# Piecewise waits for exponentials and transfers, and a value product in two halves, in a fused attention and expert kernel

**Trace summary.** One profiled execution on the slowest core, in us unless ns is written; L12 is line 12 of the kernel. 1 busy time (PEld: TensorE's weight loads), 2 busy tenths in 40 slices (PEclk: granted clock), 3 DMA queues, 4 the chain that ended last, 5 costly groups with the idle time before them and its releaser, 6 DMA issues. The chain is left out here.

```text
span 6666.2 us, 134739 instructions
## 1 busy us (share of the span) xinstructions
PE 4465.3 (67%) x47638; PEld 2117.6 (32%) x47638; DVE 5699.4 (85%) x7938; ACT 4568.9 (69%) x4949; POOL 4509.1 (68%) x3196
## 2 busy tenths in 40 slices
PE   6736666666666666666666666666666655778999
PEld 3412222222222222222222222222222233454555
DVE  7589999999999999999999999999999955873222
ACT  3338888888888888888888888888888853331111
POOL 1248888888888888888888888888888843420000
PEclk9869989998988898889888998999888877989999
DMA  3147766777766777667666766776676640010000
GB/s 117 53 88 139 138 135 138 136 138 138 140 136 135 134 140 137 136 136 139 136 137 136 138 137 135 141 137 137 136 139 134 134 117 4 0 34 3 6 6 9
DMA packets 2231909, 735.19 MB, mean 110 GB/s; under 512 B 2175779, under 2 KB 2209412, under 8 KB 2225573
## 3 DMA queue, kind: packets, MB, share of 16 engines
q1 hardware_dynamic: 2196261, 576.08, 41.8%
q0 software_dynamic: 35456, 157.33, 13.0%
HBM read 168.97 MB, written 27.26 MB: 29 GB/s over the span
## 5 line engine op out<-in xcount | busy, mean ns | idle before, releaser
L793 DVE TENSOR_SCALAR_CACHE_REDUCE scores<-ring,step 128x2048 f32<-128x2048 f32 (+2 forms) x2560 | 4791.9, 1919 | 68.5 <-PE ring L723 51.0
L871 ACT ACTIVATE n_op<-scores,bias 128x2048 uint8<-128x2048 f32 x2048 | 4077.8, 1993 | 820.2 <-DVE m_rest L800 575.3
L675 POOL CAST nT<-pairs 128x2048 f16<-128x2048 uint8 x2048 | 3794.7, 1892 | 661.3 <-DMA pairs<-n_op 638.3
L723 PE MATMUL ring<-x_all,q_op 128*128 128x512 bf16 x8192 | 2453.5, 417 | 1832.7 <-DVE scores L793 1771.8
L723 PEld LDWEIGHTS ring<-x_all,q_op 128*128 128x128 bf16 x8192 | 631.1, 102 | 3335.4 <-DVE scores L793 2797.3
L734 PE MATMUL pO<-nT,v_op 128*32 128x128 f16 x32768 | 699.8, 253 | 11.7 <-POOL nT L675 11.7
L734 PEld LDWEIGHTS pO<-nT,v_op 128*32 128x32 f16 x32768 | 598.0, 114 | 303.5 <-issue 240.1
L871 ACT ACTIVATION_READ_ACCUMULATOR n_op<-scores,bias 128x1 f32 x2048 | 387.1, 189 | 0.0
L1626 DVE TENSOR_TENSOR h_up<-h_gate,pUp 128x512 f32<-128x512 f32 x112 | 77.0, 688 | 298.1 <-ACT h_gate L1615 298.1
L1615 ACT ACTIVATE h_gate<-pGt 128x512 f32<-128x512 f32 x112 | 66.9, 597 | 337.7 <-PE pWt L1589 337.6
L1216 POOL TENSOR_TENSOR k_bd<-kT,head_mask 128x512 f32<-128x512 f32 x128 | 129.4, 1043 | 167.9 <-ACT kT L1316 167.9
(11 more groups left out here) (192 smaller groups left out, 3084.1 us busy)
## 6 DMA issues: line engine op xcount, KB each, us to landing
x_all<-keys_transposed POOLq DMA_DIRECT2D x128, 768.0 KB, 8.4
v_st<-value_integers POOLq DMA_DIRECT2D x128, 256.0 KB, 3.5
pairs<-n_op SPq DMA_TRANSPOSE x2048, 2.8
keys_transposed<-kT_s POOLq DMA_DIRECT2D x32, 384.0 KB, 3.5
x_all<-in_x SPq DMA_DIRECT2D x2, 4096.0 KB, 15.2
cT<-in_ctx_T SPq DMA_DIRECT2D x32, 256.0 KB, 3.1
q_op<-queries_transposed POOLq DMA_DIRECT2D x384, 16.0 KB, 8.1
value_integers<-v_int SPq DMA_DIRECT2D x1, 4096.0 KB, 12.2
```

Of the source, the lines that this page charges most:

```text
L675: nc.gpsimd.tensor_copy(nT[par][:, j * EK:(j + 1) * EK, :].rearrange("p (a c) b -> p a c b", c=2), src).then_inc(s_un, 1)
L723: mm = nc.tensor.matmul(slot(t, j)[:, n * BANK:(n + 1) * BANK], q_op[b][:, t * P:(t + 1) * P], k_op[b][:, at + n * BANK:at + (n + 1) * BAN ...
L793: nc.vector.tensor_scalar(score[t % 2][:, at:at + width * BANK], slot(t, j)[:, 0:width * BANK], step[b][:, t:t + 1], None, ALU.mult, ALU.m ...
L871: nc.scalar.activation(n_op[par][:, j * EW:(j + 1) * EW], score[par][:, j * EW:(j + 1) * EW], ACT.Exp, bias=bias[par][:], scale=-1.0, accu ...
```

**Timings so far.**

| what | value |
|---|---|
| median of three runs | 6670.6 us (6667.96 to 6687.93) |
| the profiled execution | 6668.46 us, span 6666.2 us |
| mean granted TensorE clock | 0.896 of full speed |
| busy, whole span: DVE, ACT, POOL, PE | 85%, 69%, 68%, 67% |
| DVE copies of scores, line 793 | 2560, 4791.9 us busy |
| exponentials, line 871 | 2048, 4077.8 us busy, 820.2 us idle before them |
| casts, line 675 | 2048, 3794.7 us busy, 661.3 us idle before them |

**Reference program.**

```python
q = _fq_sym(q, axis=-1); k = _fq_sym(k, axis=-1); v = _fq_sym(v, axis=2)
attn = jnp.einsum('bhqd,bhkd->bhqk', q, k)
attn = jax.nn.softmax(attn.astype(jnp.float32), axis=-1)
attn = _fq_unsigned(attn, axis=-1)          # 255 steps of each row's largest
out = jnp.einsum('bhqk,bhkd->bhqd', attn, v)
```

**Change tried.** A transfer of a piece also waits until the piece of two units before has been cast. The first exponential of a unit no longer waits for all casts of two units before; each exponential waits for the transfer of its own piece of two units before. The value product runs as two halves of 32 key blocks, with the fifth chunk of scores (M4) between them; its wait for the four casts stands before the first half, its signal behind the second.

```diff
-        PE_STEPS = "M2 M3 AV M4 N0 N1 FOLD".split()
+        PE_STEPS = "M2 M3 AV0 M4 AV1 N0 N1 FOLD".split()
...
                         sp.wait_ge(s_eu, exped(u, j))
+                        if exists(u - 2):
+                            sp.sem_inc(s_go, 1)
+                            sp.wait_ge(s_un, exped(u - 2, j))
                         sp.sem_inc(s_go, 1)
...
-                def value_product(u, i, b, t):
-
-                    pe.wait_ge(s_un, (u + 1) * NE)
-                    if t == 0:
+                def value_product(u, i, b, t, half):
+
+                    if half == 0:
+                        pe.wait_ge(s_un, (u + 1) * NE)
+                    if half == 0 and t == 0:
                         pe.wait_ge(s_vo, i + 1)
                         ge(pe, s_fin, i)
-                    for n in range(KT):
+                    for n in range(half * KT // 2, (half + 1) * KT // 2):
                         mm = nc.tensor.matmul(pO[32 * (n % CG):32 * (n % CG) + 32, t, :], v_op[b][:, n, :],
                                               nT[t % 2][:, n, :], start=n < CG, stop=n >= KT - CG)
-                    mm.then_inc(s_av, 1)
+                    if half == 1:
+                        mm.then_inc(s_av, 1)
...
                     if j == 0:
                         act.wait_ge(s_b, u + 1)
-                        ge(act, s_un, (u - 1) * NE)
                         if t == 0:
                             ge(act, s_den, i - 1)
+                    if exists(u - 2):
+                        act.wait_ge(s_n[par][j], (u - par) * 8)
```

More of the change, by code:

```diff
@@ L755, in period @@
                                 scores(j, b, to)
-                        elif x == "AV":
+                        elif x[0] == "A":
                             if exists(u - 2):
                                 if t > 1:
-                                    value_product(u - 2, i, hp, t - 2)
+                                    value_product(u - 2, i, hp, t - 2, int(x[2]))
                                 else:
-                                    value_product(u - 2, i - 1, 1 - hp, t - 2 + TG)
+                                    value_product(u - 2, i - 1, 1 - hp, t - 2 + TG, int(x[2]))
                         elif t == 1 and exists(i - 1):
@@ L781, in _ @@
                 for t in range(TG - 2, TG):
-                    value_product(UNITS - TG + t, HEADS - 1, 1, t)
+                    for half in range(2):
+                        value_product(UNITS - TG + t, HEADS - 1, 1, t, half)
                 fold_groups(HEADS - 1)
```

**Outcome.** The kernel now needs 1.3% less time.

The changed kernel takes 6585.56 us, the median of four runs (6573.28 to 6597.23), against 6671.62 us for the kernel before. The ratio is 0.9866, with a 95% interval of 0.984 to 0.9892: 86 us are gained.

The account below looks back on a forecast made before the run. The prediction took VectorE to bound the attention stage. Gains of 11 us (exponentials), 14 (scores) and 15 (normalising's wait for the fold) summed to 40 us, giving 6630 us, range 6560 to 6700.

Parts of the forecast that it names:

- That VectorE bounds the stage and only its idle time can be won: Attention stage: VectorE is busy 776.19 of 800 us, so only its idle time, about 24 us or 3%, can be won.
- That a fifth of the wait for the fold would go: VectorE's normalising: a fifth of its 47.5 us wait for the fold goes as the later second half keeps clock up; 15 us.
- That scores come earlier, 14 us: Fifth chunk of scores starts half a product earlier; a third of VectorE's 26.7 us wait for scores goes, 14 us.
- That exponentials come earlier, 11 us: New waits remove ScalarE's wait for casts; all 7.1 us that VectorE waited for an exponential goes, 11 us over the stage.
- this copy would start later and that ScalarE's slack would take it up: ScalarE's copy of the products waits for the second half and starts later; ScalarE's slack should absorb it.
- That all folds might go slow, 6805 us: Moved half puts every group's fold at low clock: 136 us added, about 6805 us; slower by over 0.3% had chance 0.17.

**Why the prediction was right in direction and short in size.**

**The main cause.** The gain comes from the value product's two halves alone, and for the most part through one wait: VectorE, which sets the time of the attention stage, no longer waits for a fold (eight small matmuls that sum a group's products) at low clock before it normalises a group. That wait fell from 47.5 us to 0.7 us in 3200 us of the stage, and from 74.5 us to 0.7 over the whole of it. With the halves alone and the old waits the kernel took 6566.18 us (ratio 0.9832); with the new waits alone and the product whole it took 6680.28 us, where the kernel before took 6680.3 on that chip (ratio 1.0, 0.9984 to 1.0015).

**That VectorE bounds the stage and only its idle time can be won: right.** Its idle time per group of four units (a unit is one head of 128 queries) fell from 1.12 to 0.44 us. Over 128 groups that is 0.68 x 128 = 87 us, the size of the gain. The stage of the profiled execution became 102 us shorter (4985.4 to 4883.4 us); 10 of the remaining 15 us are slightly shorter copies of scores (4791.9 us busy before, 4782.2 after).

**That a fifth of the wait for the fold would go: the step that failed.** The forecast took a gain of 15 us from this wait, a fifth of it, as if the clock would stay up in some groups only. Nearly the whole wait went, 73.8 us over the stage (74.5 to 0.7). What the clock did is seen in three kernels. Before, 29 of 82 folds between 1600 and 4800 us took 1.72 or 1.73 us instead of 0.96. Two short stretches of that kernel, the first over a fast fold and the second over a slow one, have granted clocks of 1.00 and 0.50, the latter the level of 1.2 GHz (the clock is the third number from the end):

```profile
3136.00:3138.20 2.20, 1.82 (x14) 1.38 (x14) 2.20 (x6) 1.95 (x2) 2.20 (x2) 1.00 0.51 116
...
3174.90:3178.00 3.10, 3.10 (x13) 2.29 (x12) 1.54 (x5) 3.10 (x3) 3.10 (x3) 0.50 0.39 87
```

With the halves, none of 84 folds was slow. In the changed kernel the low level was found in the middle of a unit, where a fifth chunk of scores that took 1.03 instead of 0.60 us still came before VectorE asked for it. With the whole product behind the fifth chunk, no fold was slow either. In both orders, which leave work between the fifth chunk and the next unit's first, the low level kept away from the fold. The forecast had the mechanism, a fold at low clock that VectorE waits for; its size was wrong, since a wait which is all or nothing in a group went in nearly every group at once, and the fifth had no number behind it. The Trainium skill ("TensorE: Matmul & The Clock Gate", Part 1) says that TensorE's clock is gated between 1.2 and 2.4 GHz by how busy it has been of late; the two levels agree with this case's granted 0.50 and 1.00, and which of them a fold met went with the order of the work ahead of it.

**That scores come earlier, 14 us: about right in size, its cause in part open.** VectorE's wait for scores fell by 12.4 us in 3200, and by 20 us over the whole stage (51.0 to 31.0). At the fifth chunk, where the forecast had it, it fell from 8.7 to 1.7 us in 3200. But with only the normalising moved and the product whole, the wait for scores fell as far, from 26.7 to 13.6 us; how much of it the halves took away, and how much went with the slow folds, was not separated. With all of the product behind the fifth chunk, the wait for scores rose to 228.2 us in 3200, and the kernel took 6925.98 us.

**That exponentials come earlier, 11 us: wrong.** VectorE's wait for exponentials was 7.1 us and is 7.9. ScalarE's wait of 144.6 us for casts did vanish, but it lay beside the path: ScalarE now waits 131.5 us for the second half's products, and with the new waits alone, which removed the 144.6 us too, the time stayed as it was. The forecast that this copy would start later and that ScalarE's slack would take it up was right.

**That all folds might go slow, 6805 us: it did not happen.** The clock moved the other way. That a change of order on TensorE can lose more than was feared was shown by the whole product behind the fifth chunk: it lost 246 us, through late scores and not through the fold: the granted clock fell to 0.81, and VectorE waited behind every product that took 1.90 us at the low level, and behind none that took 1.1 to 1.2.

**What stays open.** Why the low level falls where it does in each order was not shown, only that it moves with the order. The change and the halves alone have stages of equal length but medians of 6585.56 and 6566.18 us. In the profiled executions, the change's attention stage starts 30 us later than that of the halves alone (447.2 against 416.7 us), after a stage of queries that neither touches; whether this explains the other runs was not seen.

**What to carry to other kernels.**

Where a small step of one engine gates the bounding engine, see what clock it meets, group by group: here a step that was slow in a third of the groups was a wait that went almost whole, by the order of work ahead of it or by asking for its result later (moving the normalising behind the next copy of scores, in the kernel before, took 6540.52 us, better than the change). Look, too, at what a block of matmuls takes at the low clock before it is put ahead of a chunk that the bounding engine needs next: the whole product cost nothing there at 1.1 to 1.2 us, and a wait each time at 1.90. A wait of an engine with slack is not a gain, however many microseconds it has.

**What the runs showed of the hardware that was not expected.**

TensorE's clock changed with the order of steps on another engine. With the normalising moved on VectorE, and TensorE's order as it was, the granted clock between 1600 and 4800 us rose from 0.90 to 0.92 and slow folds fell from 29 of 82 to 12 of 84. How the two are linked was not shown.

The same code met different clocks in two executions. The stage of queries ahead of the attention, untouched by the change, spans 83.8 us between its first and last step before and 109.1 us in the profiled execution of the changed kernel; in the four other kernels it spans 79.4 to 85.0 us. The two stretches, before and after:

```profile
245.00:360.00 115.00, 69.19 (x299) 43.63 (x298) 67.25 (x93) 23.88 (x45) 40.48 (x29) 0.78 0.06 18
```

```profile
245.00:360.00 115.00, 96.90 (x296) 59.55 (x294) 43.56 (x93) 25.13 (x45) 37.06 (x28) 0.59 0.06 18
```

The clock was 0.78 and 0.59. So the profiled execution of the changed kernel hides 25 us of what its attention stage gained.
